# One core: another order of token groups in a mixture of experts, keys by halves, and five reorderings ahead of it

**Profile.** The page is one execution under the profiler, slowest core; times in us unless marked ns, Lnnn a source line. Parts: engine busy times, 40 slices in busy tenths (PEclk is TensorE's granted clock), DMA queues, the critical chain, the costliest instruction groups (busy, mean ns, idle before and its releaser), DMA issues. The chain is left out here.

```text
span 1581.8 us, 31078 instructions
## 1 busy us (share of the span) xinstructions
PE 1477.9 (93%) x11056; PEld 1309.9 (83%) x11057; DVE 920.4 (58%) x1741; ACT 712.1 (45%) x1425; POOL 833.5 (53%) x951
## 2 busy tenths in 40 slices
PE   8798899999999999899859998999999899999986
PEld 6577788888888888788749988998999789899876
DVE  3767677777778767788665464433233653453361
ACT  2445545555555555565415453433233643342341
POOL 2445455556666556698725566542542855354332
PEclk9999999999999999999959999999999999999999
DMA  7212211122222111222223343432422534333222
GB/s 262 66 63 75 88 59 50 63 72 82 75 75 67 62 66 64 75 93 88 99 80 91 78 88 100 104 83 54 107 58 48 135 90 103 81 94 54 32 35 25
DMA packets 64400, 125.96 MB, mean 80 GB/s; under 512 B 13369, under 2 KB 13785, under 8 KB 63724
## 3 DMA queue, kind: packets, MB, share of 16 engines
q1 hardware_dynamic: 45932, 93.81, 18.2%
q0 software_dynamic: 17920, 29.31, 10.9%
q10 hardware_dynamic: 384, 0.61, 0.1%
HBM read 89.14 MB, written 46.27 MB: 86 GB/s over the span
## 5 line engine op out<-in xcount | busy, mean ns | idle before, releaser
L1503 PEld LDWEIGHTS hidden_ps<-gT,w 128*128 128x128 f32 x2880 | 350.3, 192 | 11.3 <-ACT hT L1408 3.9
L1503 PE MATMUL hidden_ps<-gT,w 128*128 128x256 f32 x2880 | 352.9, 284 | 7.0 <-ACT hT L1408 3.5
L1530 PE MATMUL expert_ps<-w,hT 128*128 128x512 f32 x1440 | 341.0, 396 | 8.1 <-DVE og L1458 8.1
L1530 PEld LDWEIGHTS expert_ps<-w,hT 128*128 128x128 f32 x1440 | 271.9, 191 | 65.9 <-DVE og L1458 8.9
L1283 POOL TENSOR_TENSOR w<-raw,w 128x1024 fp32r<-128x1024 f32 x62 | 152.9, 2514 | 261.5 <-ACT w L1277 261.5
L1433 DVE TENSOR_TENSOR hT<-gl,hT 128x512 fp32r<-128x512 f32 x160 | 125.9, 795 | 249.0 <-ACT hT L1408 225.3
L1406 ACT ACTIVATE gl<-hidden_ps 128x512 f32<-128x512 f32 x160 | 95.7, 598 | 326.6 <-PE hidden_ps L1503 258.6
L1387 POOL DMA_INDIRECT out_dram<-og,idx x78 | 126.0, 1616 | 72.8 <-DVE og L1458 44.0
L1458 DVE TENSOR_SCALAR og<-expert_ps,kept 128x512 f32<-128x512 f32 x80 | 59.3, 749 | 156.4 <-PE expert_ps L1530 147.4
L1416 ACT ACTIVATE gT<-yk 128x256 fp32r<-128x256 f32 x160 | 67.0, 419 | 127.7 <-DVE yk L1444 118.7
L1375 POOL DMA_INDIRECT xg<-normed_tokens,idx x78 | 86.4, 1108 | 56.2 <-POOL idx L1370 30.9
(11 more groups left out here) (184 smaller groups left out, 3079.5 us busy)
## 6 DMA issues: line engine op xcount, KB each, us to landing
raw<-L_ffn_moe_w_dram SPq DMA_DIRECT2D x64, 512.0 KB
normed_tokens<-h SPq DMA_DIRECT2D x128, 65.0 KB
xa<-x_dram SPq DMA_DIRECT2D x32, 256.0 KB, 2.7
xc<-x_dram SPq DMA_DIRECT2D x32, 256.0 KB, 3.0
attended_rows<-x SPq DMA_DIRECT2D x32, 256.0 KB, 2.1
fx<-attended_rows SPq DMA_DIRECT2D x128, 64.0 KB
out_dram<-fx SPq DMA_DIRECT2D x128, 64.0 KB
fx<-qkv_rows_dram SPq DMA_DIRECT2D x1, 1536.0 KB, 6.7
```

The source lines that it names most:

```text
L1503: last = pe.matmul(pH[:, q, f * W:(f + 1) * W], w1[p][l][:, k, cols], xT[g.s % 2][r][:, k, :], start=k == 0 and n == 0, stop=k == KT - 1 a ...
L1530: last = pe.matmul(pY[:, k, :], hT[par][l][:, f, k * P:(k + 1) * P], w2[p][r][:, f, :], start=f == 0 and n == 0, stop=f == FT - 1 and n == 2)
```

**Old kernel.**

| what | value |
|---|---|
| median of the timed runs | 1587.04 us |
| profiled execution: time, span | 1583.6 us, 1581.8 us |
| mean granted TensorE clock | 0.976 |
| busy share PE, PEld, DVE, ACT, POOL | 93%, 83%, 58%, 45%, 53% |
| PE busy in 0 to 30, 200 to 600, 780 to 840, 900 to 1500 us | 23.36 of 30, 386.55 of 400, 39.99 of 60, 585.37 of 600 us |
| granted clock in 780 to 840, 1500 to 1582 us | 0.69, 0.92 |
| first product of a group, L1503, 96 matmuls of 256 columns | 11.67 us |
| second product of a group, L1530, 48 matmuls of 512 columns | 11.15 to 11.25 us |
| ACT copy of 128x512 into a low or high half (L1408) | 597 ns |
| DVE subtraction of 128x512 (L1433) | 795 ns |
| POOL scatter L1387, mean of one | 1616 ns |
| PE waiting for DVE's choices (L1056 on L782) | 3.1 us |

**Computes.**

```python
# x (8, 512, 512), ctx (8, 77, 512), all float32
x = x + xattn(layernorm(x), ctx, ctx)   # q = x@Wq+bq, k = ctx@Wk+bk, v = ctx@Wv+bv; 16 heads of 32; causal softmax; @Wo+bo
h = layernorm(x)                        # hidden states of the block below, S=8, B=512
q, k, v = layernorm(h)*w+b @ qkv_weight.T    # 16 query heads, 4 key/value heads, causal over the 8 sequences
h1 = h + attention(q, k, v) @ proj_weight.T
t = layernorm(h1)*w+b
top_p, top_i = top_k(softmax(t @ router_weight), 2); top_p /= sum(top_p)
for e in range(8):                      # at most cap = 1280 tokens of each expert, later ones dropped
    out[tokens_e] += gelu(t[tokens_e] @ w1[e]) @ w2[e] * top_p
return x + h1 + out
```

**Patch.** The order of groups becomes 3, 2, 1, 0, 4. TensorE's part of the experts is a Python loop, with no hardware loop. The keys are made of fp32r halves, which ScalarE and VectorE cut into buffers of later weights. Values are made in steps 2 to 4 and leave `stage` in part before the loads of x. A matmul that takes bank 0 or 1 after the scores waits for half of them only. VectorE turns q ahead of the second sums, chooses tiles 26 to 30 a step earlier, and leaves one weight piece to phase two. ScalarE takes the high half of odd tiles after the turned shares.

```diff
-KEY_BANKS = (6, 7, 0, 1, 2, 3, 4, 5)
+KEY_BANKS = (6, 7, 4, 5, 0, 1, 2, 3)
 LATE = NT + LP + 2
 FIRST_PIECES = {LATE: (0,), LATE + 2: (1,), LATE + 4: (2,), LATE + 6: (3,), LATE + 7: (4,), LATE + 8: (5,),
                 LATE + 9: (6,), LATE + 10: (7,)}
-LATE_LOW = {LATE + 11: 6, LATE + 12: 7}
+LATE_LOW = {LATE + 11: 6}
 VB = -(-S * SK // P)
-CHOICES = {STEPS - 7: (0, 26, 0), STEPS - 6: (0, 26, 1), STEPS - 5: (0, 26, 2), STEPS - 2: (26, 31, None)}
+VALUES = {2: ((0, 0), (1, 2)), 3: ((2, 2),), 4: ((3, -1), (4, 2))}
+VALUE_BANKS = (4, 5, 4, 6, 5)
+CHOICES = {STEPS - 7: (0, 26, 0), STEPS - 6: (0, 26, 1), STEPS - 5: (0, 26, 2), STEPS - 3: (26, 31, None)}
...
-                pe.wait_ge(*read_out[old](t_old, j_old))
+                if old == "s" and kind != "s" and place[kind, t, j] < 2:
+                    pe.wait_ge(s["shifted"], 2 * t_old + 1)
+                else:
+                    pe.wait_ge(*read_out[old](t_old, j_old))
...
+    cTh = [w[:, :, 0:S * SK] for w in wqkv]
...
+            for k in range(KT):
+                act.wait_ge(keys_in[k], 32)
+                act.activation(cTh[0][:, k, :], cT[:, k, :], ACT.Copy)
+                act.activation(wpj[0][:, k, :], rk[:, k, :], ACT.Copy).then_inc(s["key_hi"], 1)
...
+            def normed_high(i):
+
                 t = tile(i, 1)
                 if t is not None:
                     act.wait_ge(s["xt_mm"], t + 1)
                     need(act, s["q_mm"], 2 * (t // 2))
                     act.activation(xT[0][:, :, (t % 2) * P:(t % 2 + 1) * P], parts(bank("xt", t)), ACT.Copy)\
                         .then_inc(s["xt_hi"], 1)
...
+                turned_first = i % 2 == 1 and LP <= i <= FF
+                if not turned_first:
+                    normed_high(i)
...
+                if turned_first:
+                    normed_high(i)
...
+                dve.wait_ge(s["key_hi"], k + 1)
+                dve.tensor_tensor(cTh[1][:, k, :], cT[:, k, :], cTh[0][:, k, :].bitcast(F32), ALU.subtract)
+                dve.tensor_tensor(wpj[1][:, k, :], rk[:, k, :], wpj[0][:, k, :].bitcast(F32), ALU.subtract)\
+                   .then_inc(s["key_lo"], 1)
+                if k % 2 == 1:
+                    stats_x(k // 2)
...
+                if i in CHOICES and i < STEPS - 3:
+                    choose(*CHOICES[i])
                 if i in LATE_LOW:
                     dve.wait_ge(weights["counts"]["w_lo"], LATE_LOW[i])
                     weights["low"](dve, 0, 0, LATE_LOW[i])
-                if i in CHOICES:
-                    choose(*CHOICES[i])
...
-                if f is not None:
+                if f is not None and i > LATE:
...
+                f = tile(i, FF + 2)
+                if f is not None and i <= LATE:
+                    dve.wait_ge(s["exp2"], f + 1)
+                    need(dve, s["shared2"], f - 1)
+                    chained(dve.tensor_reduce(den2[:, :], p2, X, ALU.add))
+                    dve.reciprocal(rec2[:, f % 2, :], den2[:, :]).then_inc(s["rec2_done"], 1)
+                f = tile(i, FF + 1)
...
+                if i in CHOICES and i >= STEPS - 3:
+                    choose(*CHOICES[i])
                 if i <= FF:
                     if t is None:
                         sooner(i + 1)
-                    later(i + 1)
+                    if i % 2 == 1 or not LP <= i + 1 <= FF:
+                        later(i + 1)
...
+            def values(i, stage):
+
+                for b, at in VALUES.get(i, ()):
+                    if at == stage:
+                        pe.wait_ge(wv_in, 16)
+                        bank_free(pe, "val", b)
+                        n = min(P, S * SK - P * b)
+                        for k in range(KT):
+                            last = pe.matmul(bank("val", b)[0:n, :], cT[:, k, P * b:P * b + n], rv[:, k, :],
+                                             start=k == 0, stop=k == KT - 1)
+                        last.then_inc(s["val_mm"], 1)
...
+                pe.wait_ge(s["key_hi"], k + 1)
+                for n_pass, (w, c) in enumerate(PASSES):
+                    if n_pass == 1:
+                        pe.wait_ge(s["key_lo"], k + 1)
+                    for n in range(8):
+                        m, h = divmod(n, 2)
+                        final = k == KT - 1 and n_pass == 2
+                        last = pe.matmul(bank("key", n)[:, 0:HC], wpj[w][:, k, m * P:(m + 1) * P],
+                                         cTh[c][:, k, h * HC:(h + 1) * HC], start=k == 0 and n_pass == 0, stop=final)
+                        if final:
+                            last.then_inc(s["key_mm"], 1)
...
-TURN = (2, 3, 1, 4, 0)
+TURN = (3, 2, 1, 0, 4)
...
+                if isinstance(c, int) and c == 0 and i == GPE:
+                    pool.wait_ge(s["w_lo"], CH)
...
+                if isinstance(c, int) and c == 0 and i == 4:
+                    low(dve, 0, 0, CH - 1)
...
-            pipeline(pe, step)
+            for c in range(NG // PER + 1):
+                for i in range(PER):
+                    step(c, i)
```

More of the change, by code:

```diff
@@ L182, in psum_jobs, with values @@
     fz, fq, fs, fo, ft, fr = (tile(i, FF + n) for n in range(6))
-    jobs = [("xt", tx, 0, 1)] + [("pt", tp, j, 0) for j in range(4)] + [("p2t", fo, 0, 0)]
+    def values(stage):
+        return [("val", b, 0, 1) for b, at in VALUES.get(i, ()) if at == stage]
+    jobs = values(-1) + [("xt", tx, 0, 1)] + [("pt", tp, j, 0) for j in range(4)] + [("p2t", fo, 0, 0)]
+    jobs += values(0)
     if i % 2 == 0:
@@ L187, in psum_jobs @@
     jobs += [("s2", fs, 0, 1), ("o2", fo, 0, 1)]
-    if 0 <= i - 2 < VB:
-        jobs += [("val", i - 2, 0, 1)]
+    jobs += values(2)
     jobs += [("s", tq, 0, 0), ("qkv", fq, 0, 1),
@@ L201, in own_bank @@
         return 2
-    if kind in ("pt", "val"):
+    if kind == "val":
+        return VALUE_BANKS[t]
+    if kind == "pt":
         return 4 + j % 2
@@ L316, in build_main @@
         base_out = [sem(f"base_out{n}") for n in range(FX)]
-        names = ("tok_done key_mm key_done val_mm val_done wq_hi wq_lo wo_hi wo_lo piece_hi piece_lo "
+        names = ("tok_done key_hi key_lo key_mm key_done val_mm val_done wq_hi wq_lo wo_hi wo_lo piece_hi piece_lo "
                  "stat_x rstd_x normed_x xt_mm xt_hi xt_lo q_mm q_evac s_mm shifted exp_done rec_done shared pt_mm "
@@ L385, in weight_piece @@
             if n < 4:
-                return n, rqkv[:, n, :], [w[:, n, :] for w in wqkv], qkv_in
-            return n, rpj[:, n - 4, :], [w[:, n - 4, :] for w in wpj], pj_in
+                return n, rpj[:, n, :], [w[:, n, :] for w in wpj], pj_in
+            return n, rqkv[:, n - 4, :], [w[:, n - 4, :] for w in wqkv], qkv_in
         HC = S * SK // 2
@@ L412, in _, with place_values @@
             sp.dma_start(rpj, a["proj_rows"]).then_inc(pj_in, 16)
+            def place_values(i, ahead):
+                for b, at in VALUES.get(i, ()):
+                    if (at == -1) == ahead:
+                        sp.wait_ge(s["val_done"], b + 1)
+                        for seq, row, key, n in value_rows(b):
+                            sp.dma_start(va[key:key + n, seq, :, :].rearrange("p h d -> p (h d)"),
+                                         stage[row:row + n, :]).then_inc(va_in[b], 16)
             for i in range(STEPS):
+                place_values(i, True)
                 if 0 < i < NT - 2:
                     load_x(i + 2)
[L416 to L421, removed]
                 t = tile(i, LP)
@@ L425, in _ @@
                     sp.dma_start(xc[:, t % 2, :], x2d[row0(t):row0(t) + P, :]).then_inc(xc_in[t % 2], 16)
+                place_values(i, False)
                 f = tile(i, FF + 6)
@@ L608, in exponentials @@
                         act.activation(shares, shares, ACT.Exp, scale=SCALE).then_inc(s["exp_done"], 1)
+            def normed_high(i):
+                t = tile(i, 1)
+                if t is not None:
+                    act.wait_ge(s["xt_mm"], t + 1)
+                    need(act, s["q_mm"], 2 * (t // 2))
+                    act.activation(xT[0][:, :, (t % 2) * P:(t % 2 + 1) * P], parts(bank("xt", t)), ACT.Copy)\
+                        .then_inc(s["xt_hi"], 1)
             def high_halves(i):
@@ L845, in write_rows @@
                 chained(dve.tensor_copy(row_table[:, :], token))
-            for t in range(2):
-                stats_x(t)
+            for k in range(KT):
[5 more added lines that the diff above has]
+                    stats_x(k // 2)
             dve.wait_ge(s["wq_hi"], 1)
@@ L941, in _ @@
                     dve.transpose(ao, bank("o2", f)).then_inc(s["ao_done"], 1)
-                b = i - 2
-                if 0 <= b < VB:
+                for b, _ in VALUES.get(i, ()):
                     dve.wait_ge(s["val_mm"], b + 1)
@@ L992, in _ @@
                     dve.transpose(hq, parts(bank("qkv", f, 0))).then_inc(s["q_turned"], 1)
+                f = tile(i, FF + 2)
[5 more added lines that the diff above has]
+                f = tile(i, FF + 1)
```

(6 more changed lines are left out.)

**Estimate beforehand.** TensorE was taken to bound the kernel nearly everywhere; 15 us (order of groups), 1 (loop), 3 (keys) and 16 (pipeline) sum to 35 us, giving 1552 us, 8 in 10 between 1541 and 1565 us.

**After the run.** Faster: a run takes 2.7% less time than it did.

| | before | after |
|---|---|---|
| median of 4 runs (range) | 1586.75 us (1585.8 to 1589.79) | 1544.07 us (1543.18 to 1545.86) |
| ratio to before, 95% interval | | 0.9729 (0.9712 to 0.9746) |
| profiled execution: time, span | 1583.6, 1581.8 us | 1543.88, 1542.0 us |
| start of the experts' first product | 828.64 us | 807.89 us |
| from there to the end of the span | 753.2 us | 734.1 us |

Phase one and the handover end 20.75 us earlier, and the expert stage is 19.1 us shorter. Names in the views: yk are turned rows with the weight of the norm applied, og is a result weighted by its share, pT are the turned shares of the cross attention, pr its scores, xT_lo the low half of x turned, xa normalized x.

What follows compares the result with a forecast made beforehand.

Steps and rivals of the forecast that it cites:

- A group with work alone between two empty ones: Experts: the new order ends waits for yk (10.4 us), og (8.1 us) and a slow second product; 21 us gained.
- Two empty groups as neighbours: Experts 0 and 1: two empty groups become neighbours in the new order, costing about 1.5 us.
- The longer end: Kernel's end: an empty last group's two scatters of 1.6 us follow the last real ones, costing about 5 us.
- The loop: Experts: dropping TensorE's hardware loop gives 1 to 2 us.
- q ahead of the second sums: Pipeline: q turned ahead of the sums should remove most of the 9.1 us of waits at L1184.
- the delay of the shares: Pipeline, other side: later second sums delay shares 0.7 us in each of 32 steps; with fetch stalls 1592 us; slower 0.02.
- The keys: Keys as halves: 96 matmuls of 308 columns, about 14 us against 18.96 us, starting 1.3 us later; 3 us gained.
- The high half behind the turned shares: Pipeline: ScalarE's high half after the turned shares removes about half of the 10.0 us of waits for pT.
- The half wait and the earlier choice: Pipeline: half wait for banks 0 and 1 removes most of 4.9 us at L364; earlier choice most of 3.1 us.

**Why the prediction was right, and where its sum was not.**

The prediction was 1552 us (1541 to 1565 us), a gain of 35 us; measured were 1544.07 us, a gain of 42.7 us. The direction and the range held. Inside the sum, three gains were missed or too small (the slow work behind two waits, the loop, the values) and two were too large (the keys, the turned shares), so that the total came out as near as it did is in part luck.

**The main cause.** The gain has two halves of about 21 us each. Placing the expert's possibly empty groups so that groups with work stand together, with TensorE's expert code written out, made the kernel 21.0 us faster without anything else (1565.85 against 1586.86 us). The changes ahead of the experts brought the rest, 1565.85 - 1544.07 = 21.8 us. The larger parts of that are q turned ahead of the second sums (7.8 us alone) and the values moved into idle steps (7.5 us when put back alone). About 6.5 us are not split up further, and these parts need not add up, as one was measured on the kernel before and the other on the kernel after.

**A group with work alone between two empty ones.** The prediction said that such a group leaves nothing to cover the chain through gelu, and counted 21 us for waits of 10.4 us (for yk, VectorE's copy of the turned rows) and 8.1 us (for og, its weighting of a result) and for one second product at a lower clock (13.75 us). With the order alone these waits were gone, so the placement is what caused them. The chain was longer than the prediction had it: in the wait of 5.52 us gelu's chain ended after 1.0 us, and for the other 4.5 us TensorE waited for VectorE, which took in the turned rows of a later group and weighted the result of the empty group ahead. What it would give to spare VectorE the empty group's work, or to put it later, in the old order was not tried. The cost was also under-counted: the waits of 4.03 and 6.40 us also had slow work behind them (12.74 and 12.12 us for second products of 11.2 us), 4.3 us that the prediction left out. With them the expert stage adds up: 18.5 us of waits, 2.6 and 4.3 us of slow work, less 5.4 us of a longer end and 0.5 us more in the other waits, are 19.5 us; with order and written-out code the stage was 753.2 - 733.4 = 19.8 us shorter. The prediction had 16 us for both.

**Two empty groups as neighbours.** This was put at 1.5 us. In the kernel after, waits of 0.99 and 1.35 us follow the pair at experts 0 and 1, where before one of 0.42 us stood: 1.9 us. Right.

**The longer end.** It was put at about 5 us, for the two scatters of an empty last group. The stretch behind the last matmul grew from 9.8 to 15.2 us. Right, though most of it is the wait for the scatter ahead (4.91 us), which the prediction did not name.

**The loop, mis-sized.** Dropping TensorE's hardware loop was given 1 to 2 us, near the 1.7 us of waits that the profile before put down to issue. In that kernel a group with work stood at both places where the loop jumps back. The new order puts an empty group at one of them, and with the loop kept TensorE then stood idle for 4.05 us there. The order alone gave 12.2 us; with the code written out as well it gave 21.0 us. Putting the loop back into the kernel after cost 6.7 us. That the price depends on the order is argued from these waits: written-out code in the old order was not run. The Trainium skill, Runtime: NRT & Kernel Launch, section "Instruction fetch mechanics", says that instructions are refilled in blocks while the current ones run, at a cost that is mostly hidden, and that a taken branch to a block not yet there stalls. The rows agree in part: the longest wait for issue in the stage was 1.2 us with straight code alone and 4.05 us at the jump back to a skipped product, but the jumps back before cost only 0.91 and 0.76 us. That the 4 us are a refill is not shown by them, as the profile names no releaser.

**q ahead of the second sums.** The prediction expected most of the 9.1 us of waits at the pv product; alone the step measured 7.8 us, and the delay of the shares that stood against it did not come. Right.

**The values, left out of the sum.** The prediction gave no price to making the five pieces in steps 2 to 4. Putting them back into steps 2 to 6 cost 7.5 us by the medians (5.7 us by the ratios), and the fourth tile was 7.3 us later. Before, the early steps had waits of 1.6 us for xT_lo and 2.2 us for xa, while steps 5 and 6 carried 3.6 us of values each. The gain was underrated by 7.7 us: 5 us of it by order and written-out code (21.0 us where 16 us were forecast), and 2.8 us ahead of the experts (21.8 us where 19 us were forecast, with the values at nothing and other terms too large).

**The keys, not confirmed.** The prediction counted 3 us: 14 us of matmuls starting 1.3 us later. They took 15.6 us, 5.91 to 21.5 us, since the first two sets of eight needed 2.42 and 2.09 us where later ones needed 1.29 us, at a granted clock of 1.00 throughout. Against the kernel after with float32 keys the first scores came 1.5 us earlier, but that kernel took 1541.18 us, 2.9 us less, with overlapping intervals. A gain in time is not shown.

**The high half behind the turned shares, too large.** Half of the 10.0 us of waits for pT, the turned shares, was expected to go. 1.0 us went, and 3.0 us of waits for xT_lo at the pv product are new, since that half now comes later. By the waits this part of the change gave nothing; it was not tried alone.

**The half wait and the earlier choice.** A bank of PSUM is now taken once half of the scores are read, and experts are chosen a step earlier. The wait for the first half of the scores fell from 4.9 to 1.0 us and that for the choices from 3.1 to 1.6 us, as expected in direction. Of the former 3.2 us is the better start, as three other kernels with that code unchanged showed; with the values put back and the half wait kept it was 0.5 us, so the fall does not come from the values. Neither was tried alone.

**What to carry to other kernels.**

In a pipeline where some items are skipped, lay the skipped ones side by side and never with a lone working item between them: with two stages a step apart, a lone item leaves the bottleneck engine nothing to do while the other engines work through their step, for the skipped neighbours too. Count what a long wait costs behind it as well: three of the four here had 1.8 to 2.6 us of slower work after them. Then look at what stands where a hardware loop jumps back, since here a jump of about 1 us cost 4 us when the item behind it was skipped. Work that depends on little belongs into the waits of a pipeline that is filling; with two pieces of 3.6 us out of the full steps the fourth tile was 7.3 us earlier.

**What was not expected of the hardware.**

- The jump back of TensorE's hardware loop cost 0.76 to 1.23 us with a first product right behind it (in one kernel 0.71 us and soon after another 1.96 us), and 4.0 us with an empty group there, in both kernels that had the loop and the new order (4.05 and 3.96 us). Written out, the longest wait for issue in the stage was 1.2 us without the changes of phase one and 1.7 us with them.
- A wait of 2.56 us ahead of the last second product left it at 11.17 us in the kernel before, and at 12.82 us, with 0.67 granted in its first 4.6 us, in the kernel with only q turned ahead. So two equal waits cost nothing and 1.65 us behind them.
- Runs of one kernel spread by several us: float32 keys ran at 1544.92 us with a mean granted clock of 0.980 and at 1537.6 us with 0.985. The clock is not all of it, as order and written-out code alone ran at 1567.61 us with 0.978 and at 1560.99 us with 0.977. This spread is larger than the 1.5 us that the trace showed for the keys, so a step of that size has to be read from the trace and can't be taken from a few times.
